# Long convolutions by Toeplitz tiles of 64 rows, two channel groups to a tile

**Trace summary.** The page is one execution under the profiler, slowest core; times in us unless marked ns, Lnnn a source line. Parts: engine busy times, 40 slices in busy tenths (PEclk is TensorE's granted clock), DMA queues, the critical chain, the costliest instruction groups (busy, mean ns, idle before and its releaser), DMA issues. The chain is left out here.

```text
span 2003.1 us, 42930 instructions
## 1 busy us (share of the span) xinstructions
PE 1635.8 (82%) x16609; PEld 1117.7 (56%) x16609; DVE 1495.8 (75%) x3304; ACT 1156.8 (58%) x2041; POOL 255.7 (13%) x393
## 2 busy tenths in 40 slices
PE   3999997677777888857777566887979999999698
PEld 2444443455554665635555455446756777777576
DVE  6555455999995888879999677457764888888765
ACT  2888886556653232136666498225854555655387
POOL 1000000000002333300000011540011222222100
PEclk9999998899997999969999799998987999999899
DMA  5000000000000000001111300990000000000011
GB/s 191 2 2 2 2 2 1 1 1 1 1 1 1 1 1 1 1 0 43 32 32 37 100 1 1 299 302 1 0 0 2 3 3 3 3 3 3 2 37 47
DMA packets 60232, 58.28 MB, mean 29 GB/s; under 512 B 1936, under 2 KB 59536, under 8 KB 59664
## 3 DMA queue, kind: packets, MB, share of 16 engines
q1 hardware_dynamic: 60048, 55.72, 8.7%
HBM read 46.93 MB, written 8.78 MB: 28 GB/s over the span
## 5 line engine op out<-in xcount | busy, mean ns | idle before, releaser
L636 ACT ACTIVATE spike_w<-banks 128x1024 f32<-128x1024 f32 x256 | 244.6, 1025 | 46.6 <-PE banks L671 45.6
L1946 ACT ACTIVATE gqa_pr<-banks 128x768 f32<-128x768 f32 x128 | 104.1, 813 | 82.9 <-PE banks L2077 82.9
L1018 PE MATMUL banks<-wguT,fp_xqT 128*128 128x352 f32 x256 | 124.1, 573 | 25.9 <-ACT fp_xqT L957 22.0
L685 PE MATMUL banks<-spike_w,spike_vp 128*32 128x256 f32 x2048 | 137.9, 387 | 3.1 <-ACT spike_w L636 1.4
L1673 DVE SCALAR_TENSOR_TENSOR ternary_hl<-banks,ternary_hr 128x512 fp32r<-128x512 f32 x128 | 86.1, 691 | 63.4 <-ACT ternary_hr L1716 63.1
L1847 POOL TENSOR_TENSOR gqa_pr<-gqa_pr 128x256 f32<-128x256 f32 x128 | 92.9, 726 | 299.0 <-ACT gqa_pr L1946 299.0
L1874 DVE RECIPROCAL gqa_total<-gqa_total 128x128 f32<-128x128 f32 x128 | 120.0, 942 | 1.5 <-ACT gqa_total L1952 1.5
L155 DVE BATCH_NORM_STATS2 st<-x 128x6 f32<-128x128 f32 (+1 forms) x512 | 110.0, 280 | 10.4 <-DMA x<-scratch 5.8
L1859 DVE TENSOR_REDUCE gqa_nmx<-banks 128x2 f32<-128x256 f32 x128 | 52.3, 409 | 79.7 <-PE banks L2066 79.7
L1019 PE MATMUL banks<-wguT,fp_xqT 128*128 128x352 f32 x256 | 111.4, 521 | 0.0
L1029 PE MATMUL banks<-weights,fp_hq 128*128 128x128 f32 (+1 forms) x384 | 56.6, 286 | 62.7 <-DVE fp_hq L864 48.0
(11 more groups left out here) (270 smaller groups left out, 4449.8 us busy)
## 6 DMA issues: line engine op xcount, KB each, us to landing
hyena_toep<-filters SPq DMA_DIRECT2D x64, 512.0 KB, 8.8
x<-in_x SPq DMA_DIRECT2D x4, 1024.0 KB, 13.2
scratch<-x SPq DMA_DIRECT2D x16, 256.0 KB, 2.1
x<-scratch SPq DMA_DIRECT2D x16, 256.0 KB, 2.7
out<-x SPq DMA_DIRECT2D x16, 256.0 KB, 2.3
weights<-in_wf SPq DMA_DIRECT2D x1, 1551.0 KB, 8.1
raw_weights<-in_wr SPq DMA_DIRECT2D x1, 1187.5 KB, 13.3
raw_weights<-in_wr SPq DMA_DIRECT2D x1, 1120.0 KB, 14.5
```

Source lines behind the costliest of these rows:

```text
L636: act.activation(w[:, u % RING, 2 * half:2 * half + 2, :, :].rearrange("p g m n -> p (g m n)"), banks_of(u, half).rearrange("p a n -> p (a ...
L685: last = pe.matmul(outs[32 * g:32 * g + 32, :], vp[:, s % 2, mh, UNITS * g + j, :], w[:, u % RING, g, mh, :], start=(j == 0 and mh == 0), ...
L1018: pe.matmul(gate[:, half, :], xT_half, core.wguT[:, 0:FFN], start=True, stop=True)
L1946: act.activation(pr[:, n % 2, u, :, 0:ROW], Y2, ACT.Exp).then_inc(expd, 1)
```

**Starting point.**

- time, median of 3: 2004.48 us (1998.7 to 2009.61)
- profiled execution, its own time: 2004.86 us
- its span in the profile: 2003.1 us
- TensorE (PE) busy: 1635.8 us, 82%
- weight loads (PEld) busy: 1117.7 us, 56%
- VectorE (DVE) busy: 1495.8 us, 75%
- ScalarE (ACT) busy: 1156.8 us, 58%
- POOL busy: 255.7 us, 13%
- DMA of `hyena_toep`: 64 loads of 512.0 KB, 8.8 us from issue to landing

**Reference program.**

```python
res = u @ w_in.T + b_in
res = _depthwise_conv3(res.transpose(0, 2, 1), conv_w, conv_b)
res = res.reshape(B, ORDER + 1, D, L)
x = res[:, :-1]
v = res[:, -1]
h = _hyena_filter(L, D, w1, b1, w2, b2, filt_bias, filt_decay)
n_fft = 2 * L
for n in range(ORDER):
    v_fft = jnp.fft.rfft(v, n=n_fft, axis=-1)
    h_fft = jnp.fft.rfft(h[n], n=n_fft, axis=-1)
    y = jnp.fft.irfft(v_fft * h_fft, n=n_fft, axis=-1)[..., :L]
    v = y * x[:, n]
return v.transpose(0, 2, 1) @ w_out.T + b_out
```

**Change tried.** A Toeplitz tile now has 64 rows for each of two channel groups: partitions 0 to 63 hold the lower group of the pair, partitions 64 to 127 the upper. A row is read as one contiguous run over four channels, padding included: 3 * ROW + L = 1216 values. The padding falls to 64 zeros. Six such tiles are held, in place of seven. A sequence is cut into four blocks of 64 times, and each product takes 64 rows and 32 columns of the array: block 0 gives all 256 outputs, block 3 the last 64. As the values of both groups must now stand in both halves of the partitions, POOL copies the parts that stay on their partitions, and ScalarE those that change halves; the packed values have a ring of three pairs. Products and loads go by pairs, copies of products and gating by groups; the gating of a group is now one instruction.

```diff
-PAD = P
+PAD = P // 2
...
-    GR, RING, HELD = C // 4, 4, 7
+    GR, RING, HELD = C // 4, 4, 6
+    GP, V_RING, BLK_T, ROW = GR // 2, 3, P // 2, PAD + L
     groups = range(H_ORDER * GR)
+    group_pairs = range(H_ORDER * GP)
...
-        toep = sb("toep", [P, HELD, 4, L])
+        toep = sb("toep", [P, HELD, 3 * ROW + L])
...
-        def load_toeplitz(sp, n):
-
-            base = filters[n // GR, 0, PAD - P + 1:PAD]
-            at, r = base.offset + 4 * (n % GR) * (PAD + L), n % HELD
-            sp.dma_start(toep[:, r], bass.AP(filters.tensor, at, [[1, P], [PAD + L, 4], [1, L]])).then_inc(toep_in[r], 16)
+        def load_toeplitz(sp, m):
+
+            base = filters[m // GP, 0, PAD - BLK_T + 1:PAD]
+            at, r = base.offset + 8 * (m % GP) * ROW, m % HELD
+            sp.dma_start(toep[:, r], bass.AP(filters.tensor, at, [[4 * ROW, 2], [1, BLK_T], [1, 3 * ROW + L]])).then_inc(
+                toep_in[r], 16)
...
-            vg = sb2("vg", [P, RING, 2, 4, B])
+            vg = sb2("vg", [P, V_RING, 2, 2, 4, B])
             conv = sb2("conv", [P, RING, L])
             block = ctx2.enter_context(nc.Block())
-
-            def channels(n, part):
+            low, high = slice(0, BLK_T), slice(BLK_T, P)
+
+            def channels(n, part, rows=slice(0, P)):
 
                 at = part * C + 4 * (n % GR)
-                return [g[:, half, :, at:at + 4].rearrange("p b j -> p j b") for half in range(2)]
+                return g[rows, :, :, at:at + 4].rearrange("p h b j -> p h j b")
...
-                for n in groups[HELD:]:
-                    sp.wait_ge(conv_ps, n + 1 - HELD)
-                    load_toeplitz(sp, n)
+                for m in group_pairs[HELD:]:
+                    sp.wait_ge(conv_ps, m + 1 - HELD)
+                    load_toeplitz(sp, m)
...
-                for n in groups:
-                    reach(pool, conv_ps, n + 1 - RING)
-                    reach(pool, gated, n + 1 - GR)
-                    for half, v in enumerate(channels(n, H_ORDER)):
-                        last = pool.tensor_copy(vg[:, n % RING, half], v)
-                    last.then_inc(v_in, 1)
+                for m in group_pairs:
+                    reach(pool, conv_ps, m + 1 - V_RING)
+                    reach(pool, gated, 2 * (m - GP) + 2)
+                    pool.tensor_copy(vg[low, m % V_RING, 0], channels(2 * m, H_ORDER, low))
+                    pool.tensor_copy(vg[high, m % V_RING, 1], channels(2 * m + 1, H_ORDER, high)).then_inc(v_in, 1)
...
-                def convolve(n):
-                    u = n % RING
-                    pe.wait_ge(toep_in[n % HELD], 16 * (n // HELD + 1))
-                    reach(pe, v_in, n + 1)
-                    reach(pe, conv_sb, n + 1 - RING)
-                    for half in range(2):
-                        for j in range(4):
-                            last = pe.matmul(ps[32 * j:32 * j + 32, u, half * P:L], vg[:, u, half, j, :],
-                                             toep[:, n % HELD, j, 0:L - half * P], start=(half == 0),
-                                             stop=(half == 1), skip_group_check=True)
+                def convolve(m):
+                    pe.wait_ge(toep_in[m % HELD], 16 * (m // HELD + 1))
+                    reach(pe, v_in, m + 1)
+                    reach(pe, moved, m + 1)
+                    reach(pe, conv_sb, 2 * m + 2 - RING)
+                    for block_t in range(4):
+                        half, upper = block_t // 2, 1 - block_t % 2
+                        for rows, n in ((low, 2 * m), (high, 2 * m + 1)):
+                            for j in range(4):
+                                last = pe.matmul(ps[32 * j:32 * j + 32, n % RING, block_t * BLK_T:L],
+                                                 vg[rows, m % V_RING, upper, half, j, :],
+                                                 toep[rows, m % HELD, ROW * j:ROW * j + L - block_t * BLK_T],
+                                                 start=(block_t == 0), stop=(block_t == 3), skip_group_check=True)
                     last.then_inc(conv_ps, 1)
...
-                for n in groups:
-                    convolve(n)
-                    if n:
-                        turn(n - 1)
+                for m in group_pairs:
+                    convolve(m)
+                    if m:
+                        turn(2 * m - 2)
+                        turn(2 * m - 1)
+                turn(groups[-2])
                 turn(groups[-1])
...
-                for n in groups:
+
+                def move(m):
+                    reach(act, conv_ps, m + 1 - V_RING)
+                    reach(act, gated, 2 * (m - GP) + 2)
+                    act.activation(vg[low, m % V_RING, 1], channels(2 * m, H_ORDER, high), ACT.Copy)
+                    act.activation(vg[high, m % V_RING, 0], channels(2 * m + 1, H_ORDER, low), ACT.Copy).then_inc(moved, 1)
+
+                def keep(n):
                     u = n % RING
-                    reach(act, conv_ps, n + 1)
+                    reach(act, conv_ps, n // 2 + 1)
...
+                for m in group_pairs[:V_RING]:
+                    move(m)
+                for m in group_pairs:
+                    keep(2 * m)
+                    keep(2 * m + 1)
+                    if m + V_RING < len(group_pairs):
+                        move(m + V_RING)
...
-                    reach(dve, v_in, n + 1)
                     y = ps[:, RING + n % RING, 0:L].rearrange("p (h j b) -> p h j b", h=2, j=4)
-                    for half, (v, x) in enumerate(zip(channels(n, H_ORDER), channels(n, n // GR))):
-                        last = dve.tensor_tensor(v, y[:, half], x, ALU.mult)
-                    last.then_inc(gated, 1)
+                    v, x = channels(n, H_ORDER), channels(n, n // GR)
+                    dve.tensor_tensor(v, y, x, ALU.mult).then_inc(gated, 1)
```

More of the change, by code:

```diff
@@ L1349, in hyena @@
         toep_in = [sem(f"toep_in{r}") for r in range(HELD)]
-        v_in, conv_ps, conv_sb, turned, gated = (sem(n) for n in ("v_in", "conv_ps", "conv_sb", "turned", "gated"))
-        def load_toeplitz(sp, n):
-            base = filters[n // GR, 0, PAD - P + 1:PAD]
-            at, r = base.offset + 4 * (n % GR) * (PAD + L), n % HELD
-            sp.dma_start(toep[:, r], bass.AP(filters.tensor, at, [[1, P], [PAD + L, 4], [1, L]])).then_inc(toep_in[r], 16)
+        v_in, moved, conv_ps, conv_sb, turned, gated = (
+            sem(n) for n in ("v_in", "moved", "conv_ps", "conv_sb", "turned", "gated"))
+        def load_toeplitz(sp, m):
[3 more added lines that the diff above has]
+                toep_in[r], 16)
         with ExitStack() as ctx2:
@@ L1370, in _ @@
             def _(sp):
-                for n in groups[:HELD]:
-                    load_toeplitz(sp, n)
+                for m in group_pairs[:HELD]:
+                    load_toeplitz(sp, m)
             @block.gpsimd
```

**After the run.** Slower: a run takes 11.4% more time than it did.

The changed kernel takes 2231.43 us (2230.12 to 2235.53) beside 2004.33 us before: 1.1137 of the time, 95% interval [1.1103, 1.1171], 227 us slower. The convolutions alone hold the loss. The block after them starts at 1350.5 us in the profile before and at 1581.0 us after; counted from the first instruction of the Hyena stage (1133.5 and 1139.4 us), the way to that point grew from 217 to 442 us.

The account below looks back on a forecast made before the run. It took DMA to bound the convolutions before, at 1.5 us a group, and TensorE after: 32 pairs at 2.1 us, 67 us, plus 5 us, 72 for 96; counted as 76, 20 saved, giving 1984 us, range 1970 to 2003.

Parts of the forecast that it names:

- The step that failed: Toeplitz tile loads in the convolutions: 623 KB for two groups at 346 GB/s, 1.8 us a pair instead of 3.0.
- TensorE's products: Convolutions on TensorE: 64 records a pair take 1.1 to 1.7 us if all eight 64x32 tiles overlap; 2.1 us with transposes.
- Its rival: Convolutions on TensorE: upper and lower 64-row tiles do not overlap, 3.2 us a pair, kernel about 2012 us.
- The copies: Convolutions, per pair: ScalarE four copies of 0.38 us, 1.6 us; POOL 1.5 us; VectorE under 1.5 us; all below TensorE.
- The 20 us that were forecast: Saving in the convolutions: 76 us counted, with TensorE's stalls at tile switches, in place of 96 us.
- the prediction's sum: Convolutions: 32 pairs at 2.1 us, 67 us, plus 5 us to fill and drain, 72 us for 96.

**Why the prediction was wrong.**

**The main cause.** The kernel is 227 us slower because each load of a Toeplitz tile runs on 2 of the 16 DMA engines. Its source was named as 2 groups of 64 rows of 1216 values, two groups that can't be joined into 128 even steps. No record names the engines; their number is read from the share and the rate. The DMA share in the convolutions is 0.13, which is 2/16, and the rate 53 GB/s; a tile takes 11.8 us, and 26 of 32 pairs wait for theirs, 215.7 us on TensorE. With the same rows brought by two loads of 64 the kernel took 2002.54 us. With only such a source of two outer groups of rows put into the kernel before it took 2487.07 us, at the same share and rate, and with two loads a tile, each of four outer groups, 2079.06 us, at a share of 0.26 and 106 GB/s (one run each). The Trainium skill says it in DMA: Bandwidth & Descriptors, Why a DMA increments its semaphore by 16 and not by 1: the engines used are the largest number up to 16 that divides the slowest dimension (the outermost one) of both access patterns; the shares of 2/16 and 4/16 agree.

**The step that failed.** The prediction divided the 623 KB of a tile by the 346 GB/s of the loads before, got 1.8 us a pair, and so took the DMA off the path. A tile took 11.8 us at 53 GB/s, and the DMA alone set the pace. That rate belonged to a load whose source starts with 128 rows. A rate can be carried over only with the form of the transfer, and the diff had changed it. The prediction named no way in which the loads could become slower.

**TensorE's products.** The prediction gave 1.1 to 1.7 us for the 64 records of a pair, and 2.1 us for a pair with its transposes, if all eight tiles of 64 x 32 overlap. They do: at the full granted clock the records took 1.37 us from the first start to the last end, and a pair 1.89 us where nothing held it up. Its rival, that upper and lower tiles do not overlap, with 3.2 us a pair, fell. (The rival's time was also summed wrong: 32 pairs at 3.2 us and 5 us to fill are 107 us, 11 above the 96 of before, which gives about 2016 us and not 2012.)

**The copies.** ScalarE was put down at four copies of 0.38 us. Two of them, from `hyena_g` with its strided values, took 0.63 us, so that it is busy 1.9 us a pair with its two product copies (0.66 us together), and no longer well below TensorE. POOL with 1.2 us and VectorE with 1.4 us stayed below, as said. None of this set the time.

**The 20 us that were forecast.** They are there, but only without Toeplitz traffic: with the reloads left out, so that old tiles were used again, the kernel took 1982.3 us. With two loads a tile it took 2002.54 us, no faster than before (ratio 0.9993 [0.9976, 1.001]), because TensorE stopped 12 times, 17.0 us in all, in the middle of products. So with its tiles in time the kernel would still not have gained the 20 us: the prediction's sum had no term for the supply of instructions. Before, a pair's 36 matmul records and as many weight loads spread over 3.0 us; in the change 68 and as many come in 1.89 us, three times as many a microsecond, while the tiles keep the DMA engines busy.

The stops come 248 or 252 instructions apart (once twice 248). The profile's instruction queue brings 16 KB at a time, and each of the 12 stops ends 1.35 to 1.67 us after such a transfer has landed. The Trainium skill, Runtime: NRT & Kernel Launch, Instruction fetch mechanics, has blocks of 16 KiB or 256 instructions. This agrees with the size of the transfers and with the distance: it is 248 across the starts of two pairs and 252 across one, and four instructions a pair that the profile doesn't count would make both 256. The Trainium skill calls the cost of crossing a block mostly hidden there. In the convolutions of the kernel before no such stop is listed, and with two loads a tile they sum to 17.0 us.

What the loads change is mostly when such a transfer starts, and less how long it takes. At the same place of the program (after 15 records of pair 12) it started 1.08 us ahead of the stop and took 1.31 us beside the loads, and the stop lasted 1.59 us; without the reloads it started 2.07 us ahead and took 1.18 us, and the stop lasted 0.49 us. What the start waits for no run shows.

These runs line up. The stretch runs from the first instruction of the Hyena stage to the block after the convolutions and, like the stops, is that of the profiled execution; the time is the median:

| kernel | stops of TensorE | stretch | time |
|---|---|---|---|
| before | none, but 14.7 us of waits for tiles | 217.0 us | 2004 to 2005 us |
| two loads of 64 rows | 17.0 us | 212.8 us | 2002.54 us |
| the same, rows of 1024 bytes | 12.9 us | 205.1 us | 1995.07 us |
| one load of 128 rows | 9.6 us | 203.5 us | 1990.64 us |
| no reloads | 2.7 us | 193.6 us | 1982.3 us |

From first to last of the changed ones the stops shrink by 14.3 us and the stretch by 19.2. The rest was not split further; after the long stops TensorE also ran a while at its lower clock (with two loads, the four transposes took 1.11 us after the stop of 3.15 us, and 0.66 us at the full clock). That the stops are late instruction fetches is inferred from their distance, from the transfers that land ahead of their ends, and from their shrinking without the loads; no record of TensorE names them.

**Why the loads stayed slow on 16 engines.** Loads into 64 partitions came at 221 GB/s with rows of 4864 bytes and 200 with rows of 1024, at shares of 0.97 and 0.91. Loads into 128 partitions came at 346 GB/s with rows of 1024 bytes in the kernel before, and with rows of 4864 bytes at 240 GB/s at a share of only 0.69, and at up to 436. So the half of the partitions counts, not the row. The kernels with 64 also have twice the loads, but their engines show hardly a pause between them. The Trainium skill, SBUF — State Buffer, Door 1: The DMA port swizzle, has partitions 0 to 63 on 8 of 16 ports with about 218 GB/s, and says under "Can I just issue two DMAs to hit both halves?" that two loads to both halves serialize. The rates here agree with both.

At 221 GB/s a pair's 608 KB take 2.8 us, more than the 1.9 us of its work on TensorE (an estimate from these rows). So two loads a tile could not have kept up with TensorE for long; the tiles loaded ahead and the stops kept this from showing as a wait.

**What to carry to other kernels.**

Read the source and destination of a load as lists of sizes before its rate is taken from the rows of another: the outermost size sets how many engines share it, and a DMA share near 2/16 or 4/16 in a stretch that waits for loads gives it away at once. A tile made of two halves came at the full rate in no run here: as one transfer it got 2 engines, and as two of 64 partitions all engines, but 200 to 221 GB/s. Only one transfer over 128 partitions in even steps was faster, and such steps do not read the second group's filters from where they lie. Where a change cuts products into more and shorter ones beside heavy loads, count the instructions too, and look in the trace for stops marked "issue" that come at a fixed distance.

**What the runs showed that was not expected.**

- One DMA engine moved 26.5 GB/s (53 over 2, 106 over 4) with rows of 4096 and 4864 bytes; with rows of 1024 bytes into 128 partitions the 16 moved 346, 21.6 each.
- Loads into 64 partitions came at 200 to 235 GB/s with the engines busy 0.91 of the time or more; with 128 they went to 436.
- Naming 128 rows as 2 x 64 with even steps changed neither transfers nor time (2004.23 us); a gap of one element in the steps made it 2487.07 us.
- TensorE stopped up to 3.15 us in the middle of products beside heavy loads, and up to 0.7 us without them, each time until 1.3 to 1.7 us after a 16 KB instruction transfer had landed.
- While TensorE waited for tiles its granted clock fell to 0.53 to 0.57, close to the lower of its two levels (1.2 of 2.4 GHz): the products of a pair then took 2.39 us in place of 1.37. It cost little, as the pairs came 11.8 us apart.
